# The last network of a fused two-layer program reads the scan's outputs by channels, and its norm's factor is multiplied in behind the gates' products

## The chip, the cores and the metric

The program runs on all 8 cores of one Trainium2 chip, one launch, every core on its own block of 128 tokens (half a sequence), with no exchange between cores. The metric is the device time of the slowest core in microseconds. The execution of a program on the profiler gives for each core the span from its first to its last instruction; the device time lies about 2 us above the span of the slowest core.

## The reference, cut to what matters

```python
x = x + xattn(_layernorm(x), ctx_1024, ...)         # 16 heads
x = x + moe(_layernorm(x), ...)                     # 8 experts, 2 chosen, one shared
x = x + scan(ctx_1024, z=_layernorm(x), ...)        # z has the scan's y multiplied by silu(z)
x = x + ffn(_layernorm(x), gate_w, up_w, down_w, gate_scale, up_scale, down_scale)

def _layernorm(x, eps=1e-05):
    m = jnp.mean(x, axis=-1, keepdims=True)
    v = jnp.var(x, axis=-1, keepdims=True)
    return (x - m) / jnp.sqrt(v + eps)

# scan: y (channels by time) from a state recurrence over 16 states
y = y + D[None, :, None] * u
y = y * silu(z)                                     # z: (B, 256 channels, 256 tokens)
return jnp.swapaxes(y, 1, 2)

# ffn: weights rounded to float8_e4m3 and back, 256 -> 768 -> 256
gate = silu((x @ q8(gate_w)) * gate_scale)
up = (x @ q8(up_w)) * up_scale
return ((gate * up) @ q8(down_w)) * down_scale
```

As z is the normalised x read as (channels, tokens), the product y * silu(z) multiplies channel rows of the scan with token rows of x; its result is transposed and added to x. So the last residual of a core's 128 tokens is x plus the transposes of two 128x128 products, one from x's rows of the core's own block (OWN) and one from those of the other block (OTHER).

## The kernel before

One program is written out by hand for the five engines; semaphores alone order them, and each engine takes its instructions in the order of its own block in the code. There is no planner. The stages are the attention of both token blocks with the scan's pairs in between on VectorE, ScalarE and POOL; the first network (`ITEMS`: ten items, five chunks of weights for the block OTHER, then five for OWN; `gate_up`, `hid_transposes` and `down` on TensorE, `hidden` on VectorE); and then the part that the change is in, the last residual and the last network. In the background of the ten items VectorE rounds the last network's weights (`rounding`, four instructions for each of six parts), and ScalarE and VectorE prepare its down weights raw_down (rows scaled by `scale_rows`, columns by `scale_columns`, which marks `down_ready`).

The end of the kernel, in the order of the work, with the engine of each step:

- TensorE ends the last `down`; it leaves in PSUM bank 0 the residual of the block OWN before the scan's part.
- VectorE, `residual(OWN)` (L982): statistics (L743, L746, L749), from the variance rstd; a copy of the residual into SBUF, xs. POOL raises the variance to the power -0.5 (`inverse_root`, L1064).
- VectorE, `norm_shift` (L753): minus mean times rstd. ScalarE, `z_gate` (L698): silu of the normalised rows. VectorE, `gate_y` (L1000): times the scan's ys, into yz. All of it is done once for OTHER (while TensorE still works on the first network) and once for OWN.
- TensorE (L511, L513): for each half of the channels, xs (by a product with the identity) and the transpose of yz are summed in `channels_of[e]` (banks 0 and 6).
- VectorE, `last_statistics` (L987 to L993): statistics of both halves, copies of them into xs, the variance for POOL's power; then `normalise` (L758) into xn.
- TensorE: xs into bank 0 for the down product's sum (L517), two transposes of xn into bank 1 (L295).
- ScalarE (L726) and VectorE (L1032, L1033, L1035) split the transposed, normalised x into three bf16 parts, x_parts.
- TensorE, `hidden_part` (L528): gate and up products of the three parts with the rounded weights, 72 products of 128x128x128 in bf16. They go into banks 2 to 7, a pair of the six 128-row tiles of the hidden layer in a bank for the gate and one for up. The first part of pairs 0 and 1 goes first; then pair by pair the second and third parts, and for pair 2 all three.
- ScalarE (L729): silu of the gate's sums out of PSUM, scaled by gcoef; VectorE (L1040): times up, a pair at a time.
- TensorE (L545): the down product, six fp32 products on top of xs in bank 0; VectorE (L1042): copy to SBUF; SyncE writes it out.

`keep_clock(n)` (L318) is n fp32 products of the identity with itself; the three numbers of `WARM` say how many stand at three places between these steps. `link` makes VectorE wait for its own last instruction. The last network's overflow check (`overflow_largest`, L889 and L890; `overflow_flag`, L894 and L895) is four small VectorE instructions whose result, nan_flag, ScalarE adds in L726.

VectorE's own order in this stretch is:

```python
norm_shift(OTHER, LN_Z_OTHER); sum_y()
gate_y(OTHER); scale_columns()
residual(OWN, LN_Z_OWN); overflow_largest()
norm_shift(OWN, LN_Z_OWN); overflow_flag()
gate_y(OWN); last_statistics()
normalise(LN_FP8, (OWN,))
```

Of the kernel before, what the change touches and what calls it, by code (L numbers as in the profile page):

```python
# [10 lines left out]
ALU = mybir.AluOpType  # L11
# [3 lines left out]
P = 128  # L15
# [60 lines left out]
WARM = (4, 4, 1)  # L76
# [7 lines left out]
def build_program(nc, x, ctx_t, ctx_seq, wkv, wq, wo, ffn0, ffn1, small, mask, down_scale, bc_rows, out):  # L84
    stack = ExitStack()
    with stack:
# [3 lines left out]
        def sem(name):  # L90
            return stack.enter_context(nc.semaphore(name))
# [67 lines left out]


# [9 lines left out]
        hid1 = ring_flat[:, 0:HID1].rearrange("p (j n) -> p j n", j=J1)  # L170
        round16 = [raw1[k].bitcast(BF16) for k in range(2)]
# [5 lines left out]
        channels_of = [bank[0][:, 0:P], bank[6][:, 0:P]]  # L177

# [4 lines left out]
        def small_(name):  # L183
# [43 lines left out]
        g1_filled, u1_filled, h1_silu, h1_ready, d1_done, out_ready = (  # L227
            sem(n) for n in ("g1_filled", "u1_filled", "h1_silu", "h1_ready", "d1_done", "out_ready"))

        LN_ATT, LN_MOE_OTHER, LN_MOE_OWN, LN_Z_OTHER, LN_Z_OWN, LN_FP8 = range(6)  # L230
        XN_ATT, XN_OTHER, XN_OWN, XN_FP8 = range(4)
# [55 lines left out]
        def _(pe):  # L287
# [254 lines left out]
            pe.wait_ge(down_ready, 2)  # L542
            for j in range(J1):
                pe.wait_ge(h1_ready, j // 2 + 1)
                last = mm(bank[0][:, 0:D], hid1[:, j, :], raw1[2][:, j * D:(j + 1) * D], start=False, stop=j == J1 - 1)  # L545
# [3 lines left out]
        def _(act):  # L549
# [144 lines left out]
            def z_gate(tb):  # L694
                act.wait_ge(z_shift, side(tb))
                if tb == OWN:
                    act.wait_ge(xs_kept, 1)
# [497 lines left out]
```

## Time and profile before

| | us |
|---|---|
| median of 3 runs | 149.18 (148.28 to 149.81) |
| the profiled execution's own time | 147.76 |
| its span on the slowest core (core 2) | 145.8 (all cores 143.7 to 145.8) |
| busy in the span: TensorE, VectorE, ScalarE, POOL | 135.7, 111.9, 75.4, 43.1 |

The granted TensorE clock of every core is 1.00 of full speed. The busy time of TensorE is not a measure of its load, since matmuls overlap and their ends are modelled. The rows below are of core 2. In a timeline row, "x12" says that 12 instructions in a row were merged; an fp32 product shows as two matmul records (the four products of `keep_clock(4)` as x8), a bf16 product as one. "[0.79 <-ACT yz L698]" is the idle time of the engine ahead of the row and what ended it. The share of a mean row says little here: the steps of this stretch run one after the other, and their start times are what is read.

### The profile page before, as it was taken

To read this page: it belongs to the slowest core of one execution; us is meant where nothing else is said; L and a number is where in the kernel's file an instruction comes from. 1 tells how busy PE (TensorE), PEld (TensorE's weight loads), DVE (VectorE), ACT (ScalarE), POOL (GpSimd) and SP (SyncE) were. 2 spreads that over 40 slices of the span, in tenths; PEclk is the share of its full clock that TensorE was granted. 3 is DMA by queue.
4 is the path that set the end of the run, shared out by engine and by line. 5 is a ranking of instruction groups with operands and counts; after the bars stand their busy time and mean duration, and the time that the engine had idled before them with its cause. 6 is when DMAs were issued, how large, how long until landed. Compare 5 with 4: busy or idle time off the path is not lost.

```text
span 145.8 us, 2033 instructions; the slowest of 8 cores (143.7 to 145.8 us)
## 1 busy us (share of the span) xinstructions
PE 135.7 (93%) x644; PEld 100.8 (69%) x644; DVE 111.9 (77%) x284; ACT 75.4 (52%) x191; POOL 43.1 (30%) x36
## 2 busy tenths in 40 slices
PE   6994999998799999999999999999999999988892
PEld 5862678456486868686685786577777777866791
DVE  0476537996979698999993778799799999886331
ACT  3034567949949696959598621234627222211330
POOL 2100000009341625439419969250500001002000
PEclk9999999999999999999999999999999999999999
DMA  3889915899990299537999800000000000000001
GB/s 97 162 120 368 332 56 119 107 363 297 341 406 30 18 229 353 227 21 103 87 257 316 367 29 0 0 0 0 2 4 0 0 0 0 0 2 0 4 0 36
DMA packets 4652, 17.70 MB, mean 121 GB/s; under 512 B 514, under 2 KB 1698, under 8 KB 3746
## 3 DMA queue, kind: packets, MB, share of 16 engines
q1 hardware_dynamic: 4352, 17.24, 42.9%
q10 hardware_dynamic: 290, 0.33, 0.9%
q8 instruction: 5, 0.08, 0.2%
q14 instruction: 5, 0.04, 0.1%
HBM read 17.42 MB, written 0.16 MB: 121 GB/s over the span
## 4 chain that ended last, share of the span: by engine, by line
PE 45%; DVE 16%; DMA 13%; POOL 10%; ACT 7%; issue 5%; SPq 1%; POOLq 0%; DVEq 0%
PE bank L461 13%; PE bank L482 7%; DMA c_rows<-bc_rows 7%; DMA w<-in_wkv 7%; POOL ring L1076 5%; PE bank L355 4%; DVE dtu L798 4%; PE bank L343 4%; POOL ypair L1089 3%; PE bank L528 3%; DVE ring L810 3%; PE bank L389 3%; PE bank L472 2%; PE bank L379 2%; DVE prob L836 2%
## 5 line engine op out<-in xcount | busy, mean ns | idle before, releaser
L1076 POOL TENSOR_TENSOR ring<-dtu,b_rows 128x1024 f32<-128x1024 f32 x8 | 22.9, 2865 | 34.7 <-DVE dtu L804 26.4
L810 DVE TENSOR_TENSOR_SCAN ring<-da,ring 128x1024 f32<-128x1024 f32 x8 | 24.1, 3012 | 3.4 <-POOL ring L1076 3.4
L461 PE MATMUL bank<-w,xnt 128*128 128x352 f32 x80 | 25.2, 460 | 0.0
L609 ACT ACTIVATE prob<-prob,s_min 128x256 f32<-128x256 f32 x32 | 15.9, 497 | 10.7 <-DVE s_min L836 10.7
L461 PEld LDWEIGHTS bank<-w,xnt 128*128 128x128 f32 x80 | 15.0, 189 | 7.0
L558 ACT ACTIVATE pt<-bank 128x512 f32<-128x512 f32 (+1 forms) x26 | 13.5, 551 | 10.8 <-PE bank L472 10.8
L389 PE MATMUL bank<-wo_sb,ot 128*128 128x256 f32 x64 | 15.8, 388 | 0.9 <-ACT ot L558 0.9
L355 PE MATMUL bank<-kt,qt 128*128 128x256 f32 x64 | 15.2, 380 | 0.8 <-ACT kt L558 0.8
L379 PE MATMUL bank<-pt,vv 128*128 128x512 f32 x32 | 15.2, 598 | 0.5 <-ACT pt L558 0.5
L1089 POOL TENSOR_TENSOR ypair<-ypair,ring 128x512 f32<-128x512 f32 x7 | 11.1, 1580 | 15.6 <-DVE ring L817 15.0
L602 ACT ACTIVATE da<-dtt,acoef 128x255 f32<-128x255 f32 x32 | 14.3, 499 | 2.0 <-DVE dtu L804 2.0
L343 PE MATMUL bank<-xnt,wq_sb 128*128 128x256 f32 x64 | 15.2, 381 | 0.0
L836 DVE CUSTOM_DVE_ANT_0 prob<-bank,mask_bias 128x256 f32<-128x256 f32 x32 | 12.0, 419 | 3.3 <-PE bank L355 3.0
L482 PE MATMUL bank<-w,pt 128*128 128x256 f32 (+1 forms) x60 | 14.5, 379 | 0.0
L1064 POOL TENSOR_TENSOR rstd<-rstd,neg_half 128x1 f32<-128x1 f32 (+1 forms) x6 | 3.8, 639 | 35.7 <-DVE rstd L749 33.1
L389 PEld LDWEIGHTS bank<-wo_sb,ot 128*128 128x128 f32 x64 | 11.5, 190 | 3.9 <-ACT ot L558 1.6
L355 PEld LDWEIGHTS bank<-kt,qt 128*128 128x128 f32 x64 | 12.0, 190 | 2.7 <-issue 1.2
L343 PEld LDWEIGHTS bank<-xnt,wq_sb 128*128 128x128 f32 x64 | 12.1, 190 | 1.9 <-issue 0.3
L686 ACT ACTIVATE prob<-bank 128x352 f32<-128x352 f32 x10 | 4.6, 464 | 14.7 <-PE bank L461 14.7
L482 PEld LDWEIGHTS bank<-w,pt 128*128 128x128 f32 (+1 forms) x60 | 10.7, 190 | 1.1
L849 DVE TENSOR_SCALAR prob<-prob,s_inv 128x256 f32<-128x256 f32 x32 | 11.0, 406 | 0.3
L369 PEld LDWEIGHTS bank<-sm,prob 128*128 128x128 f32 x64 | 7.3, 141 | 4.8 <-issue 3.2
(147 smaller groups left out, 199.8 us busy)
## 6 DMA issues: line engine op xcount, KB each, us to landing
w<-in_ffn SPq DMA_DIRECT2D x5, 1088.0 KB, 13.7
b_rows<-bc_rows SPq DMA_DIRECT2D x4, 512.0 KB, 6.3
wo_sb<-in_wo SPq DMA_DIRECT2D x1, 2048.0 KB, 16.2
wq_sb<-in_wq SPq DMA_DIRECT2D x1, 1024.0 KB, 11.5
c_rows<-bc_rows SPq DMA_DIRECT2D x4, 256.0 KB, 9.3
wq_sb<-in_wq SPq DMA_DIRECT2D x1, 768.0 KB, 11.9
raw_down<-in_ffn SPq DMA_DIRECT2D x1, 768.0 KB, 16.3
raw_gate<-in_ffn SPq DMA_DIRECT2D x1, 768.0 KB, 17.0
```

Of the source, the lines that this page charges most:

```text
L343: last = mm(bank[2][:, h * T:(h + 1) * T], wq_sb[:, half, d, w], xnt[:, d, :], start=d == 0, stop=d == DB - 1)
L355: last = mm(bank[3 + h][:, tb * T:(tb + 1) * T], qt[:, g % 2, h, tb * P:(tb + 1) * P], kt[:, g, :], start=True, stop=True)
L379: last = mm(bank[7][:, :], vv[:, s, g * P:(g + 1) * P], pt[:, g % 2, s, :, :].rearrange("p h t -> p (h t)"), start=s == 0, stop=s == ST - 1)
L389: last = mm(sums[tb][:, 0:D], ot[:, g, h, tb * P:(tb + 1) * P], wo_sb[:, 2 * g + h, :], start=g == 0 and h == 0, stop=g == G - 1 and h == 1)
L461: last = mm(bank[2 + 2 * n + m % 2][:, 0:CH], xnt[:, d, tb * P:(tb + 1) * P], w0[k][:, at:at + CH], start=d == 0, stop=d == DB - 1)
L482: last = mm(sums[tb][:, 0:D], hidt[0:rows, m % HT, n, :], w0[k][0:rows, DOWN_AT + n * D:DOWN_AT + (n + 1) * D], start=m == ITEMS_OF[tb][0] ...
L602: nc.scalar.activation(da[:, p % 2, i, e, 1:T], dtt[:, e, 1:T], ACT.Exp, scale=acoef[:, e, v:v + 1]).then_inc(da_ready, 1)
L609: last = nc.scalar.activation(p, p, ACT.Exp, bias=s_min[:, i:i + 1], scale=-1.0, accum_out=s_sum[:, i:i + 1])
L810: v_.tensor_tensor_scan(chained, da[:, p % 2, :, :, :].rearrange("p n e l -> p (n e l)"), chained, 0.0, ALU.mult, ALU.add).then_inc(scanne ...
L836: last = v_.tensor_tensor_reduce(out=prob[:, g % PR, h, tb, :], in0=bank[3 + h][:, tb * T:(tb + 1) * T], in1=mask_bias[:, :], scale=-(floa ...
L1076: gp.tensor_tensor(ring[:, p % 2, :, :, :], dtu[:, :, :].unsqueeze(1).to_broadcast([P, 2, ET, T]), b_rows[:, at:at + 2, :].unsqueeze(2).to ...
L1089: gp.tensor_tensor(ypair[:, :, :, :], ypair[:, :, :, :], ring[:, p % 2, :, :, T - P:T], ALU.add).then_inc(y_added, 1)
```

## The change

The residual of the block OWN is stored centred (`xs_c`, minus its mean) instead of copied. The last network's input is summed by TensorE directly with the channels on the partitions, in bank 7 (`centred`): the scan's products yz are multiplied by constant 128x128 blocks, `centre[0]` = identity minus 1/256 and `centre[1]` = -1/256, which takes the mean over the 256 channels away, and xs_c is transposed by the identity. The normalised rows xn, their two transposes and the product with the identity ahead of the down product are gone. ScalarE and VectorE make the three bf16 parts from the centred, not yet normalised x. The factor of the norm (one for each token, and tokens are now along the free dimension of the gate's and up's sums) is spread over the partitions by one TensorE product (`inv_diag` times `centre[1]`), copied to SBUF by ScalarE (`inv_rows`), and multiplied into the gate's sums on VectorE before the silu. The up's sums aren't scaled: for them the factor is applied to the down product's result, in the last VectorE instruction, which also adds xs. `scale_columns` is called half by half, the overflow check moves ahead of gate_y(OTHER), `norm_shift(OWN)` goes, and `WARM` is (2, 1), two places with three products in all. POOL makes the two constant blocks early on. The diff, cut to its core (names of new tiles and semaphores are left out):

```diff
-WARM = (4, 4, 1)
+WARM = (2, 1)
...
+        LAST = OTHER
+        centred, inv_spread = bank[7][:, 0:D], bank[1][:, D:D + P]
...
+            pe.wait_ge(centre_ready, 1)
+            pe.wait_ge(yz_ready, side(OTHER))
+            for e in BOTH:
+                mm(centred[:, e * P:(e + 1) * P], centre[e != OTHER][:, :], yz[:, OTHER, :], start=e == OWN, stop=False)
+            mm(channels_of[OTHER], yz[:, OTHER, :], ident, start=True, stop=False)
             keep_clock(WARM[0])
-            pe.wait_ge(xs_kept, 1)
-            for e in (OTHER, OWN):
-                channels = channels_of[e]
-                mm(channels, ident, xs[:, OWN, e * P:(e + 1) * P], start=True, stop=False)
-                pe.wait_ge(yz_ready, side(e))
-                mm(channels, yz[:, e, :], ident, start=False, stop=True).then_inc(yt_filled, 1)
-
+            pe.wait_ge(xs_centred, 1)
+            for e in BOTH:
+                mm(centred[:, e * P:(e + 1) * P], xs_c[:, e * P:(e + 1) * P], ident, start=False, stop=False)
+            mm(channels_of[OTHER], ident, xs_c[:, P:D], start=False, stop=True).then_inc(yt_filled, 1)
+            mm(channels_of[OWN], ident, xs_c[:, 0:P], start=True, stop=False)
+            pe.wait_ge(yz_ready, side(OWN))
+            for e in BOTH:
+                last = mm(centred[:, e * P:(e + 1) * P], centre[e != OWN][:, :], yz[:, OWN, :], start=False, stop=e == OTHER)
+            last.then_inc(xt_filled, 1)
+            mm(channels_of[OWN], yz[:, OWN, :], ident, start=False, stop=True).then_inc(yt_filled, 1)
             keep_clock(WARM[1])
-            pe.wait_ge(xs_kept, 3)
-            mm(bank[0][:, 0:D], ident, xs[:, OWN, :], start=True, stop=False)
-            ln_transpose(XN_FP8, misc, (OWN,))
-            keep_clock(WARM[2])
...
+                if pair == 2 and i == 0:
+                    pe.wait_ge(xs_kept, 2)
+                    pe.wait_ge(x_middle, 1)
...
+                if pair == 0:
+                    pe.wait_ge(diag_ready, 1)
+                    mm(inv_spread, centre[1][:, :], inv_diag[:, :], start=True, stop=True).then_inc(inv_spread_done, 1)
...
# ScalarE
+                    act.wait_ge(xs_centred, 1)
+                    act.wait_ge(rstd_ready, LN_Z_OWN + 1)
+                    nc.scalar.activation(yz[:, tb, :], xs_c[:, 0:P], ACT.Silu, scale=rstd[:, tb:tb + 1]).then_inc(z_silu, 1)
...
-            nc.scalar.activation(x_parts[0][:, :, :], misc[:, 0:D].rearrange("p (d t) -> p d t", d=DB), ACT.Identity, bias=nan_flag[:, 0:1]).then_inc(xt_ready, 1)
+            nc.scalar.activation(x_parts[0][:, :, :], centred.rearrange("p (d t) -> p d t", d=DB), ACT.Identity, bias=nan_flag[:, 0:1]).then_inc(xt_ready, 1)
+            act.wait_ge(inv_spread_done, 1)
+            copy(inv_rows, inv_spread).then_inc(inv_ready, 1)
             for j in range(J1):
-                act.wait_ge(g1_filled, j // 2 + 1)
-                nc.scalar.activation(hid1[:, j, :], tile1(0, j), ACT.Silu, scale=gcoef[:, j:j + 1]).then_inc(h1_silu, 1)
+                act.wait_ge(g1_scaled, j // 2 + 1)
+                nc.scalar.activation(hid1[:, j, :], gated1[:, j, :], ACT.Silu, scale=gcoef[:, j:j + 1]).then_inc(h1_silu, 1)
...
# VectorE
-                    v_.tensor_copy(xs[:, OWN, :], sums[OWN][:, 0:D]).then_inc(xs_kept, 1)
+                    v_.tensor_scalar(xs_c[:, :], sums[OWN][:, 0:D], mv[:, OWN, 0:1], None, ALU.subtract).then_inc(xs_centred, 1)
+
+            def channels(e):
+                dve.wait_ge(yt_filled, side(e))
+                last = v_.bn_stats(bn[:, e, :], channels_of[e])
+                if e == OWN:
+                    link(last)
+                    link(v_.bn_aggr(mv[:, LAST, :], bn[:, :, :].rearrange("p a n -> p (a n)")))
+                    v_.tensor_scalar(rstd[:, LAST:LAST + 1], mv[:, LAST, 1:2], EPS, None, ALU.add).then_inc(mv_ready, 1)
+                v_.tensor_scalar(xs[:, OWN, e * P:(e + 1) * P], channels_of[e], mv[:, OWN, 0:1], None, ALU.add).then_inc(xs_kept, 1)
...
+            overflow_largest()
+            overflow_flag()
             gate_y(OTHER)
-            scale_columns()
-
+            scale_columns(0)
             residual(OWN, LN_Z_OWN)
-            overflow_largest()
-            norm_shift(OWN, LN_Z_OWN)
-            overflow_flag()
+            channels(OTHER)
             gate_y(OWN)
-            last_statistics()
-            normalise(LN_FP8, (OWN,))
+            channels(OWN)
...
+            dve.wait_ge(rstd_ready, LN_FP8 + 1)
+            v_.tensor_scalar(inv_diag[:, :], ident, rstd[:, LAST:LAST + 1], -float(D), ALU.mult, ALU.mult).then_inc(diag_ready, 1)
+            scale_columns(1)
+
+            def gate_scaled(pair):
+                dve.wait_ge(g1_filled, pair + 1)
+                v_.tensor_tensor(gated1[:, 2 * pair:2 * pair + 2, :], tile1(0, 2 * pair, 2).rearrange("p (j t) -> p j t", j=2),
+                                 inv_rows.unsqueeze(1).to_broadcast([P, 2, P]), ALU.mult).then_inc(g1_scaled, 1)
...
+            dve.wait_ge(inv_ready, 1)
+            gate_scaled(0)
+            gate_scaled(1)
+            gate_times_up(0)
+            gate_times_up(1)
+            gate_scaled(2)
+            gate_times_up(2)
             dve.wait_ge(d1_done, 1)
-            v_.tensor_copy(xs[:, OWN, :], bank[0][:, 0:D]).then_inc(out_ready, 1)
+            v_.scalar_tensor_tensor(xs[:, OWN, :], bank[0][:, 0:D], rstd[:, LAST:LAST + 1], xs[:, OWN, :], ALU.mult, ALU.add).then_inc(out_ready, 1)
...
# POOL, behind inverse_root(LN_ATT, ...)
+            gp.memset(centre[1][:, :], -1.0 / D)
+            pool.wait_ge(early_in, 16)
+            gp.tensor_scalar(centre[0][:, :], ident, 1.0 / D, None, ALU.subtract).then_inc(centre_ready, 1)
```

`gate_times_up` is the loop body of before (L1037 to L1040) for one pair.

## Rows read from the trace of the kernel before

**Rows 1.** timeline of TensorE, slowest core: start us, us, engine, line, operation [idle before]

```profile
12.32 1.10 PE L308 MATMUL bank<-ctx,w 128*128 128x256 f32 x4 [1.08 <-DMA w<-in_wkv]
...
126.86 2.76 PE L482 MATMUL bank<-w,pt 128*128 128x256 f32 x12
129.46 1.05 PE L318 MATMUL bank<-sm 128*128 128x128 f32 x8
131.20 0.49 PE L511 MATMUL bank<-xs,sm 128*128 128x128 f32 x2 [0.68 <-DVE xs L982]
131.52 0.39 PE L513 MATMUL bank<-sm,yz 128*128 128x128 f32 x2
...
132.69 0.49 PE L513 MATMUL bank<-sm,yz 128*128 128x128 f32 x2 [0.55 <-DVE yz L1000]
...
136.24 0.38 PE L528 MATMUL bank<-qt,raw_gate 128*128 128x128 bf16 x4 [0.43 <-ACT qt L726]
...
140.32 2.81 PE L545 MATMUL bank<-raw_down,ring 128*128 128x256 f32 x12
```

**Rows 2.** timeline of VectorE, slowest core, last 18 us

```profile
128.04 0.29 DVE L1000 TENSOR_TENSOR yz<-yz,ys 128x128 f32<-128x128 f32 x1 [0.79 <-ACT yz L698]
128.25 1.82 DVE L883 TENSOR_TENSOR raw_down<-raw_down,dscale 128x768 f32<-128x768 f32 x2
129.98 0.42 DVE L743 BATCH_NORM_STATS2 bn<-bank 128x6 f32<-128x256 f32 x1
...
130.73 0.41 DVE L982 COPY xs<-bank 128x256 f32<-128x256 f32 x1
131.06 0.16 DVE L889 TENSOR_SCALAR largest<-largest 128x4 f32<-128x4 f32 x1
...
132.34 0.29 DVE L1000 TENSOR_TENSOR yz<-yz,ys 128x128 f32<-128x128 f32 x1 [0.38 <-ACT yz L698]
...
133.21 0.30 DVE L990 BATCH_NORM_STATS2 bn<-bank 128x6 f32<-128x128 f32 x1 [0.18 <-PE bank L513]
133.55 0.21 DVE L991 BATCH_NORM_AGGREGATE mv<-bn 128x2 f32<-128x12 f32 x1
133.79 0.15 DVE L992 TENSOR_SCALAR rstd<-mv 128x1 f32<-128x1 f32 x1
133.86 0.28 DVE L993 COPY xs<-bank 128x128 f32<-128x128 f32 x1
...
136.13 0.43 DVE L1032 TENSOR_TENSOR qt<-bank,qt 128x256 f32<-128x256 f32 x1 [1.04 <-ACT qt L726]
136.59 0.29 DVE L1033 CAST qt<-qt 128x256 bf16<-128x256 f32 x1
136.92 0.43 DVE L1035 TENSOR_TENSOR qt<-qt 128x256 bf16<-128x256 f32 x1
...
140.59 0.42 DVE L1040 TENSOR_TENSOR ring<-ring,bank 128x256 f32<-128x256 f32 x1 [0.78 <-PE bank L528]
143.16 0.42 DVE L1042 COPY xs<-bank 128x256 f32<-128x256 f32 x1 [2.15 <-PE bank L545]
```

**Rows 3.** timeline of ScalarE, slowest core, last 18 us

```profile
131.75 0.49 ACT L698 ACTIVATE yz<-xs,shift,rstd 128x128 f32<-128x128 f32 x1 [3.81 <-DVE shift L753]
135.62 0.47 ACT L726 ACTIVATE qt<-bank,nan_flag 128x256 bf16<-128x256 f32 x1 [3.38 <-PE bank L295]
```

**Rows 4.** timeline of POOL, slowest core, last 18 us

```profile
134.02 0.55 POOL L1064 TENSOR_TENSOR rstd<-rstd,neg_half 128x1 f32<-128x1 f32 x1 [2.58 <-DVE rstd L992]
```

**Rows 5.** ScalarE's groups by shape: line, operation, count | busy us, mean ns | idle

```profile
L729 ACT ACTIVATE ring<-bank,gcoef 128x128 f32<-128x128 f32 x6 | 1.9, 364 | 2.5 <-PE bank L528 2.5
...
L592 ACT ACTIVATE ys<-uu,dhalf 128x128 f32<-128x128 f32 x2 | 0.7, 406 | 0.0
```

**Rows 6.** the page's busy tenths of POOL in 40 slices

```profile
POOL 2100000009341625439419969250500001002000
```

**Rows 7.** stretch of 4 us: busy us of each engine, then granted clock, DMA share, GB/s

```profile
12.00:16.00 4.00, 2.91 (x12) 2.12 (x12) 2.12 (x8) 1.02 (x3) 0.00 (x0) 1.00 1.05 412
```

More of the change, by code:

```diff
@@ L158, in build_program @@
         nan_flag = sb("nan_flag", [P, 1])
+        centre = [sb("centre_own", [P, P]), sb("centre_other", [P, P])]
+        xs_c = sb("xs_c", [P, D])
+        inv_diag = sb("inv_diag", [P, P])
         HID, HT = 4, 2
@@ L170, in build_program @@
         hid1 = ring_flat[:, 0:HID1].rearrange("p (j n) -> p j n", j=J1)
+        gated1 = ring_flat[:, HID1:2 * HID1].rearrange("p (j n) -> p j n", j=J1)
+        inv_rows = ring_flat[:, 2 * HID1:2 * HID1 + P]
         round16 = [raw1[k].bitcast(BF16) for k in range(2)]
@@ L540, in _ @@
                         hidden_part(pair, n, i)
-            pe.wait_ge(down_ready, 2)
+                if pair == 0:
+                    pe.wait_ge(diag_ready, 1)
+                    mm(inv_spread, centre[1][:, :], inv_diag[:, :], start=True, stop=True).then_inc(inv_spread_done, 1)
             for j in range(J1):
+                if j % (J1 // 2) == 0:
+                    pe.wait_ge(down_ready, 1 + j // (J1 // 2))
                 pe.wait_ge(h1_ready, j // 2 + 1)
-                last = mm(bank[0][:, 0:D], hid1[:, j, :], raw1[2][:, j * D:(j + 1) * D], start=False, stop=j == J1 - 1)
+                last = mm(bank[0][:, 0:D], hid1[:, j, :], raw1[2][:, j * D:(j + 1) * D], start=j == 0, stop=j == J1 - 1)
             last.then_inc(d1_done, 1)
@@ L694, in z_gate @@
             def z_gate(tb):
-                act.wait_ge(z_shift, side(tb))
-                if tb == OWN:
-                    act.wait_ge(xs_kept, 1)
-                nc.scalar.activation(yz[:, tb, :], xs[:, tb, 0:P], ACT.Silu, scale=rstd[:, tb:tb + 1], bias=shift[:, tb:tb + 1]).then_inc(z_silu, 1)
+                if tb == OTHER:
+                    act.wait_ge(z_shift, 1)
+                    nc.scalar.activation(yz[:, tb, :], xs[:, tb, 0:P], ACT.Silu, scale=rstd[:, tb:tb + 1], bias=shift[:, tb:tb + 1]).then_inc(z_silu, 1)
+                else:
+                    act.wait_ge(xs_centred, 1)
+                    act.wait_ge(rstd_ready, LN_Z_OWN + 1)
+                    nc.scalar.activation(yz[:, tb, :], xs_c[:, 0:P], ACT.Silu, scale=rstd[:, tb:tb + 1]).then_inc(z_silu, 1)
             def scale_rows(half):
@@ L877, in mark_overflow, with scale_columns @@
                 link(v_.scalar_tensor_tensor(w, nan_part[half], 0.0, w, ALU.mult, ALU.add))
-            def scale_columns():
-                dve.wait_ge(dsc_in, 16)
-                for half in range(2):
-                    w = raw1[2][:, half * PART1 // 2:(half + 1) * PART1 // 2].rearrange("p (j d) -> p j d", d=D)
-                    v_.tensor_tensor(w, w, dscale[:, :].unsqueeze(1).to_broadcast([P, J1 // 2, D]), ALU.mult).then_inc(down_ready, 1)
+            def scale_columns(half):
+                if half == 0:
+                    dve.wait_ge(dsc_in, 16)
+                w = raw1[2][:, half * PART1 // 2:(half + 1) * PART1 // 2].rearrange("p (j d) -> p j d", d=D)
+                v_.tensor_tensor(w, w, dscale[:, :].unsqueeze(1).to_broadcast([P, J1 // 2, D]), ALU.mult).then_inc(down_ready, 1)
             def overflow_largest():
@@ L1113, in _ @@
             inverse_root(LN_Z_OWN, OWN, OWN)
-            inverse_root(LN_FP8, OWN, OWN)
+            inverse_root(LN_FP8, LAST, LAST)
 def kernel(x, ctx_1024, mask_BxS2_bf1, L0_xattn_Wq, L0_xattn_Wk, L0_xattn_Wv, L0_xattn_Wo, L0_ffn_gate_w, L0_ffn_w_gate,
```

25 lines of the change are left out of this document (9 added, 16 removed).

## The prediction

> **What bounds the kernel now.** I read the chain of waits first (it ends in the last network on TensorE and in one VectorE copy), then the timelines of the engines over the last 20 us on the slowest core, then the groups of instructions by shape for prices. TensorE works without a pause up to the last down product of the block's first network, which ends at 126.86 + 2.76 = 129.62 us; from there to the start of the last network's products at 136.24 it mostly waits for others [rows 1]. The reader should follow one thread there. The residual's statistics start at 129.98, not at 129.65, because VectorE is still scaling raw_down [rows 2]. The copy xs ends at 131.14 and TensorE follows at 131.20; the second gate product yz ends at 132.63 and TensorE follows at 132.69 [rows 1, 2]. Then come the last statistics (133.21 to 133.94), the power on POOL (to 134.57), the normalised rows, their transposes, and ScalarE's first bf16 part at 135.62 [rows 2 to 4]. The products take 4.08 us, the down product 2.81, and the last copy starts at 143.16 [rows 1, 2]. So this stretch is latency bound, and only its end is TensorE bound. The new code meets the old one up to 129.62, so I price the difference in the start of the last VectorE instruction, 143.16; behind it nothing changes but its operation, and a three-operand VectorE instruction with 256 columns of PSUM took 0.42 us, as the copy did [rows 2]. The profiled execution took 147.76 us with a span of 145.8.
>
> **Prices of hand-overs, from the same rows.** TensorE end to VectorE 0.03 (143.13 to 143.16); VectorE end to TensorE 0.06; ScalarE to VectorE 0.04 (136.09 to 136.13), to TensorE 0.15 (to 136.24); an fp32 product of 128 columns is a pair of records: the next one starts 0.32 later after a pause (131.20 to 131.52), in a stream 0.22 after it ((1.05 - 0.16)/4 with the fillers), and it ends 0.39 after its start [rows 1 to 3].
>
> **Residual and centring.** The check for overflow (four instructions of about 0.16) moves ahead of gate_y(OTHER), which stands after 0.79 us of idle time: free, and covered by the wait for ScalarE's gate. scale_columns is halved, so 0.91 of its 1.82 us is gone from in front of the residual; VectorE is free at 129.17 and the residual starts at 129.65, **0.33 earlier** [rows 2]. xs_c (a subtraction in place of the copy, 0.41 as before) ends at 130.81, TensorE starts on it at 130.87. What TensorE is given before that (three products and two fillers, 5 x 0.22 = 1.1 us from 129.46) is over at 130.6, so it costs nothing; without that cover it would delay xs_c. Its three products start at 130.87, 131.19 and 131.41, and the third ends at 131.80.
>
> **A new wait in front of the gate.** channels(OTHER) now stands on VectorE's queue ahead of gate_y(OWN). Its wait ends at 131.83; statistics and addition take 0.41 before the next can start (0.30 and 0.28, each overlapping the next by 0.08), so gate_y(OWN) runs 132.24 to 132.53. ScalarE's gate (power done at 131.11, gate at 131.22 to 131.7) would have let it run at about 131.8: of a gain of 0.5 only 0.10 is left. TensorE then starts at 132.59: products at 132.59, 132.91 and 133.13; the centred bank is complete at 133.30, the channels at 133.52.
>
> **The norm leaves the way to the products.** Before, ScalarE's first part started at 135.62 [rows 3]; now it waits only for the centred bank: 133.32. **2.30 us earlier**, and the products start at 133.94, not 136.24. The four fillers between cost nothing, as TensorE waits anyway.
>
> **What is late next: the statistics stand in front of x_left.** On VectorE the last statistics run 133.55, 133.89, 134.13, the addition at 134.20; x_left could start at 133.83 but starts at 134.41, then the cast at 134.87 and the third part at 135.20, ending 135.63 (spacings 0.46 and 0.33, length 0.43) [rows 2]. TensorE finishes the first 16 products (16 of 72 in 4.01 us: 0.89) at 134.83, waits for the cast until 135.21 and for the third part until 135.68: 0.63 of pause, against 0.07 before. Pair 0 ends at 136.35.
>
> **The norm's factor comes back in.** The new fp32 product (0.22) runs at 136.35 and ends at 136.74; the diagonal is ready by 135.9 and costs nothing, the power on POOL (0.55) ends at 134.94, long before [rows 4]. ScalarE's copy of it: 0.36, taken from ScalarE's 128 columns out of PSUM [rows 5]; SBUF's 0.41 is the other bound. inv_rows at 137.13. scale_columns(1) runs 135.8 to 136.7 under this wait. The products end at 136.57 + 56 x 0.0557 = 138.80 (before 140.32).
>
> **The gates' round trip becomes three hops.** Before: silu out of PSUM, times up. Now: times inv_rows on VectorE (not in the trace; nearest is VectorE's 256 columns out of PSUM with an SBUF operand, 0.42; ends 0.29 and 0.54, a factor from the 128-column product and one from it plus half), then silu out of SBUF (the trace has 0.406 against 0.364 out of PSUM [rows 5]; a pair then takes 0.70 and the next starts 0.60 after it), then times up (0.42). In order: scaled(0) 137.16, scaled(1) 137.50, silu pairs 137.62 and 138.22, up(0) 138.35, up(1) 138.95, scaled(2) 139.29 to 139.71, silus 139.76 to 140.46, up(2) 140.49 to 140.91. The down product starts at 138.83 and after four of six products (0.44 each, 2.66/6) would be at 140.60, but must wait for up(2) until 140.97; two products with a restart (0.1) end at 142.1, the last VectorE instruction starts at 142.13.
>
> By the Trainium skill, VectorE: DVE Perf Modes, section on the TRN2 errata, a VectorE read out of PSUM carries a longer fixed part than one out of SBUF (120 cycles against 58), which would speak against three more PSUM reads. VectorE's 256 columns took 0.42 us out of PSUM and 128 columns out of SBUF 0.29 [rows 2], which leaves 0.13 for 128 columns and nothing for the memory. By the page's formula (an estimate from it) the three would take 0.39 each, and the end would come some 0.1 us earlier.
>
> **Sum:** +0.33 (residual), +0.10 - 0.33 (gate), +2.20 (no power, normalise, transposes), -0.56 (pause for x_left), -0.22 (extra product), -0.49 (the down product starts 0.03 late, waits 0.37 and restarts with 0.1) is **1.0 us earlier** (142.13 against 143.16). On the profiled execution that is 146.7; the median of the runs shown, 149.18, is 1.4 above it, so I predict 148.1. Two POOL instructions are new early on, where POOL is idle from slice 3 to slice 9 [rows 6]: nothing. All cores run this stretch with the same shapes, so the slowest core gets the gain whole.
>
> **Bounds.** scaled twice on the thread: -0.26 to +0.24; silus at 0.364 or at the 0.49 with two pointers: -0.2 to +0.25; the copy 0 to +0.05. But the end can't come before TensorE's own stream: 138.83 + 2.66 + 0.18 = 141.67, 1.5 us earlier. So 0.5 to 1.5 us of gain.
>
> **Rivals.**
> (a) The hand-overs of the gates are shorter than priced, and the down product never waits: for it speaks that only 0.37 us have to be saved over seven hops; against it that all prices are measured ones. 1.5 us, 147.7. Chance 0.22.
> (b) The gain goes in VectorE's queue: channels(OTHER) waits longer, or the three hops cost 0.1 more each. 0.5 us or less is left: 148.7 to 149.2. Chance 0.12.
> (c) Slower: TensorE's clock falls. The fillers go from nine to three, and TensorE pauses 0.8 us (131.80 to 132.59), then twice before 135.7. If the granted clock were at the lower level from 133.94 on, the products would take 8.0 and not 4.0, the down product 5.3 and not 2.7, the extra one 0.2 more: the end at about 147.9, 4.8 later, 154.0. Each us of products at half speed adds one, so it decides once about a fifth of that stretch (1.4 of 6.9 us, the gain and the 0.37 of slack) is at half speed. Against it: the clock is 1.00 in a stretch that begins in a pause of 1.08 us [rows 1, 7], and the new pauses are shorter; real products take the fillers' place. Chance 0.05. The Trainium skill, TensorE: Matmul & The Clock Gate, Part 1, says that idle time halves the clock, and Part 4 that transposes don't count as work; by the second the lost transposes would be no loss. No row here shows a fall.
> (d) The forecast, 148.1, with 0.61.
>
> **How the numbers follow.** The bounds give 147.7 to 148.7; the runs of before spread from 0.9 below to 0.6 above their median, which widens it, with (a) and (b), to 147.0 to 149.2. One per cent, what a measurement can tell, is 1.49 us: 147.69. (a) lies on it, half of it counts as faster, and the scatter brings a quarter of (d): 0.11 + 0.16, 0.27. Slower by 1%: (c) and a little of (b): 0.07. Within: 0.66.
>
> **What would show it.** After: residual right behind the down product; gate_y(OWN) released by channels(OTHER), not by ScalarE; ScalarE's first part 2.3 us earlier; a pause of 0.4 and one of 0.25 on TensorE behind 16 products; a wait of the down product for the last h1; clock 1.00 throughout. Wrong if x_left isn't late, if the down product doesn't wait, or if a stretch has a lower clock.

## The result, and the profile after

The changed kernel ran in 148.81 us (median of 20 runs, 146.6 to 150.65), the kernel before in 149.18 (20 runs); the ratio is 0.9942, with a 95% interval of 0.9915 to 0.9969, which is 0.87 us of 149.18. (The ratio leaves out the executions in which half of the chip ran slower at a lower clock, or whose time lay more than 1.5% above the kernel's fastest, so it is not the ratio of the two medians.) The forecast was 148.1, a gain of 1.0 us. The interval excludes 1, so the kernel is faster; but the gain is below the 1% that the prediction took as the least that a measurement can tell, which was the outcome to which it gave the most (0.66). The profiled execution took 147.33 us with a span of 145.2 on its slowest core, core 6; the granted clock of every core was 0.999 or 1.000.

One number carries the comparison: the **distance** from the modelled end of the last down product of the first network to the start of the last VectorE instruction. Before, it was 13.54 us on the slowest core, and 13.52 to 13.54 on all eight; after, it was 12.63 to 12.64 on all eight. So the stretch in which the change lies became 0.90 us shorter, and its last instruction took 0.48 and not 0.42. What lies ahead of it differs from core to core and run to run by 2 us and more, with nothing of the change in it.

TensorE of the changed kernel, core 6, a timeline (start us, us, engine, line, operation, idle time before it and what ended it):

```profile
127.22 2.76 PE L493 MATMUL bank<-w,pt 128*128 128x256 f32 x12
...
131.31 0.71 PE L527 MATMUL bank<-sm,xs_c 128*128 128x128 f32 x4 [0.20 <-DVE xs_c L1012]
...
133.08 0.49 PE L532 MATMUL bank<-yz,centre_own 128*128 128x128 f32 x2 [0.62 <-DVE yz L1028]
...
134.45 0.38 PE L548 MATMUL bank<-qt,raw_gate 128*128 128x128 bf16 x4 [0.21 <-ACT qt L754]
...
135.76 0.86 PE L548 MATMUL bank<-qt,raw_gate 128*128 128x128 bf16 x8 [0.26 <-DVE qt L1060]
136.46 0.61 PE L548 MATMUL bank<-qt,raw_up 128*128 128x128 bf16 x8
136.90 0.44 PE L564 MATMUL bank<-inv_diag,centre_other 128*128 128x128 f32 x2
...
139.44 3.14 PE L570 MATMUL bank<-raw_down,ring 128*128 128x256 f32 x12
```

The last down product ends at 127.22 + 2.76 = 129.98. The centred rows are taken up at 131.31 and the scan's second gate product at 133.08. The products of the last network start at 134.45, 4.47 behind the down product, against 6.62 before (136.24 - 129.62 [rows 1]). Then there are two pauses that were hardly there before: 135.76 is the start of the second part of pair 0, with 0.26 of idle shown, and its eight products take 0.86, the next eight 0.61. In the kernel before the same eight took 0.67, with no idle time shown ahead of them (core 2):

```profile
137.13 0.67 PE L528 MATMUL bank<-qt,raw_gate 128*128 128x128 bf16 x8
```

The down product takes 3.14 us, not 2.81 [rows 1]: 0.33 of that is a wait inside it.

VectorE of the same core:

```profile
130.02 0.43 DVE L773 BATCH_NORM_STATS2 bn<-bank 128x6 f32<-128x256 f32 x1 [0.47 <-PE bank L493]
...
130.78 0.47 DVE L1012 TENSOR_SCALAR xs_c<-bank,mv 128x256 f32<-128x256 f32 x1
132.28 0.30 DVE L1017 BATCH_NORM_STATS2 bn<-bank 128x6 f32<-128x128 f32 x1 [1.03 <-PE bank L528]
132.50 0.33 DVE L1022 TENSOR_SCALAR xs<-bank,mv 128x128 f32<-128x128 f32 x1
132.75 0.28 DVE L1028 TENSOR_TENSOR yz<-yz,ys 128x128 f32<-128x128 f32 x1
134.06 0.30 DVE L1017 BATCH_NORM_STATS2 bn<-bank 128x6 f32<-128x128 f32 x1 [1.03 <-PE bank L534]
134.39 0.21 DVE L1020 BATCH_NORM_AGGREGATE mv<-bn 128x2 f32<-128x12 f32 x1
...
134.70 0.34 DVE L1022 TENSOR_SCALAR xs<-bank,mv 128x128 f32<-128x128 f32 x1
134.96 0.41 DVE L1059 TENSOR_TENSOR qt<-bank,qt 128x256 f32<-128x256 f32 x1
...
137.69 0.76 DVE L1070 TENSOR_TENSOR ring<-bank,ring 128x256 f32<-128x256 f32 x2 [0.46 <-ACT ring L583]
...
139.46 0.42 DVE L1078 TENSOR_TENSOR ring<-ring,bank 128x256 f32<-128x256 f32 x1 [0.17 <-ACT ring L759]
139.80 0.42 DVE L1070 TENSOR_TENSOR ring<-bank,ring 128x256 f32<-128x256 f32 x1
140.98 0.42 DVE L1078 TENSOR_TENSOR ring<-ring,bank 128x256 f32<-128x256 f32 x1 [0.76 <-ACT ring L759]
142.62 0.48 DVE L1089 SCALAR_TENSOR_TENSOR xs<-bank,rstd,xs 128x256 f32<-128x256 f32 x1 [1.22 <-PE bank L570]
```

ScalarE of the same core:

```profile
131.58 0.40 ACT L726 ACTIVATE yz<-xs_c,rstd 128x128 f32<-128x128 f32 x1 [3.29 <-POOL rstd L1111]
133.83 0.47 ACT L754 ACTIVATE qt<-bank,nan_flag 128x256 bf16<-128x256 f32 x1 [1.85 <-PE bank L532]
137.38 0.28 ACT L583 ACTIVATE ring<-bank 128x128 f32<-128x128 f32 x1 [3.07 <-PE bank L564]
...
140.25 0.69 ACT L759 ACTIVATE ring<-ring,gcoef 128x128 f32<-128x128 f32 x2 [0.82 <-DVE ring L1070]
```

Three things are to be seen. First, the gate on ScalarE is done at 131.58 + 0.40 = 131.98, but VectorE multiplies it only at 132.75, since the statistics of the first half (132.28) and the addition (132.50) stand ahead of it on the queue; before, it followed ScalarE by 0.10 [rows 2, 3]. Second, ScalarE's first part is ready at 134.30, but x_left starts at 134.96, behind the statistics and the second addition; before, VectorE took it up 0.04 after ScalarE [rows 2]. Third, the last pair is multiplied by the factor at 139.80, behind the pair before it (139.46), its silus follow at 140.25, and the product with up at 140.98; TensorE has been at the down product since 139.44.

The three stretches of TensorE on this core (busy us of PE, PEld, DVE, ACT and POOL with counts, then the granted clock, the DMA's share, GB/s):

```profile
129.98:134.45 4.47, 3.44 (x28) 2.90 (x26) 2.27 (x9) 0.88 (x2) 0.55 (x1) 1.00 0.00 0
134.45:139.44 4.99, 4.67 (x74) 4.30 (x75) 3.85 (x11) 1.55 (x5) 0.55 (x1) 1.00 0.02 3
139.44:142.60 3.16, 3.10 (x15) 2.09 (x12) 1.18 (x3) 0.69 (x2) 0.00 (x0) 1.00 0.00 0
```

The clock is 1.00 from the down product to the end, although the fillers went from nine to three.

### The profile page after: what moved, and what is told of

Same layout as the page of the kernel before. It is cut to its first block, busy times and chain, and to the rows that moved or that the text cites. A ratio compares the mean times of both kernels' runs of the same rounds, so it can differ in the third digit from the quotient of the medians.

```text
span 145.2 us, 2037 instructions; the slowest of 8 cores (143.6 to 145.2 us)
## 1 busy us (share of the span) xinstructions
PE 135.2 (93%) x642; PEld 100.4 (69%) x642; DVE 113.2 (78%) x286; ACT 75.6 (52%) x192; POOL 43.7 (30%) x38
## 4 chain that ended last, share of the span: by engine, by line
PE 45%; DVE 17%; DMA 14%; POOL 10%; ACT 7%; issue 3%; SPq 1%; ACTq 0%; DVEq 0%; POOLq 0%
PE bank L472 13%; PE bank L493 9%; DMA w<-in_wkv 7%; DMA c_rows<-bc_rows 7%; POOL ring L1123 5%; PE bank L366 4%; DVE dtu L828 4%; PE bank L354 4%; POOL ypair L1136 3%; DVE ring L840 3%; PE bank L400 3%; PE bank L483 2%; PE bank L390 2%; DVE prob L866 2%; DVE prob L879 2%
## 5 line engine op out<-in xcount | busy, mean ns | idle before, releaser
L583 ACT ACTIVATE pt<-bank 128x512 f32<-128x512 f32 (+1 forms) x26 | 13.5, 550 | 10.9 <-PE bank L483 10.8
L711 ACT ACTIVATE prob<-bank 128x352 f32<-128x352 f32 x10 | 4.6, 463 | 14.7 <-PE bank L472 14.7
```

## The experiments

All differ from the changed kernel by the edit shown, except the two that name the kernel before. Distances are given for all eight cores of an execution. In all but one kernel (the kernel before without fillers) they agree to 0.03 us, so a difference of 0.3 us can be read from one profiled execution, where a ratio is known to 0.3% at best. Where a ratio is given, it comes from several timed executions; of the other versions there is one execution each, and they are read by the distance alone.

**The changed kernel again.** Its ratio on this chip is the reference for those of the gate's order and of all three orders, which were timed there too.

> The changed kernel again, on the same chip as the next three. In its trace the last VectorE instruction starts 12.64 us after the last down product of the first network ends (kernel before: 13.54), and the profiled lengths should repeat to 0.05 us. Theory (latency chain): 12.6. Time 0.994 of the kernel before, within 0.003.

Measured: distance 12.63 to 12.64 on all cores; ratio 0.9965 (0.9921 to 1.0009). The distance repeats to 0.01 us, though this execution had a span of 147.0 us. That span has another cause, told at the end of this section.

**The gate ahead of the statistics.**

```diff
-            channels(OTHER)
             gate_y(OWN)
+            channels(OTHER)
```

> One edit: gate_y(OWN) stands ahead of channels(OTHER) on VectorE. Theory: the statistics ahead of the gate hold up all that follows, so ScalarE now releases the gate (0.04 after its silu), the second gate product runs 0.7 us earlier, and the whole rest with it: distance from the last down product to the last VectorE instruction 11.95 us instead of 12.64, time 0.990 of the kernel before. Rival (the wait was covered by POOL's power or by TensorE's own stream): the distance stays above 12.4.

Measured: distance 11.98 to 11.99, ratio 0.9866 (0.9827 to 0.9904). VectorE, core 3 of this run:

```profile
131.11 0.29 DVE L1028 TENSOR_TENSOR yz<-yz,ys 128x128 f32<-128x128 f32 x1 [0.84 <-ACT yz L726]
131.31 0.29 DVE L1017 BATCH_NORM_STATS2 bn<-bank 128x6 f32<-128x128 f32 x1
```

The gate product is released by ScalarE again, and the statistics of the first half come behind it. The distance fell by 0.65 us, all of which the change had put there: a wait of its own making took nearly three quarters as much as the whole change gained (0.65 against 0.90). The rival, that POOL's power or TensorE's stream covers the wait, falls.

**The last pair's factor ahead of the second pair's product.**

```diff
             gate_times_up(0)
-            gate_times_up(1)
             gate_scaled(2)
+            gate_times_up(1)
```

> One edit: gate_scaled(2) stands ahead of gate_times_up(1). Theory: the down product waited for the last pair, because that pair's factor stood behind another pair's product on VectorE; the last silus run 0.55 us earlier, the down product runs without a pause, 2.81 us from its start at 9.46, distance 12.3 instead of 12.64. Rival (TensorE's stream sets the end and its pause is made by the profile's model): 12.6, with the pause still shown.

Measured: distance 12.31 to 12.33. ScalarE and then TensorE, core 3 of this run:

```profile
138.37 0.69 ACT L759 ACTIVATE ring<-ring,gcoef 128x128 f32<-128x128 f32 x2 [0.24 <-DVE ring L1070]
```

```profile
138.15 2.83 PE L570 MATMUL bank<-raw_down,ring 128*128 128x256 f32 x12
```

ScalarE waits 0.24 us for the last pair, not 0.82, and the down product's twelve records take 2.83 us, not 3.14. The 0.31 us is the wait inside the down product, as the prediction placed it. The pause was real, not one of the profile's model.

**The addition into xs behind the bf16 parts.** `channels(OWN)` leaves its addition out, and it is called later (the part of the edit that matters):

```diff
+            keep_channels(OWN)
             dve.wait_ge(rstd_ready, LN_FP8 + 1)
             v_.tensor_scalar(inv_diag[:, :], ident, rstd[:, LAST:LAST + 1], -float(D), ALU.mult, ALU.mult).then_inc(diag_ready, 1)
```

> One edit: the addition into xs of the second half stands behind the third bf16 part, not ahead of x_left. Theory: x_left was late by this and by the statistics; it starts 0.26 us earlier, TensorE's two pauses shrink by as much, distance from the last down product to the last VectorE instruction 12.4 us instead of 12.64. Rival: the factor's product on TensorE, not x_left, holds the gates; then 12.6.

Measured: distance 12.37 to 12.38, 0.26 less, as expected; the products end 0.26 earlier as well (the down product starts 9.20 after the last one of the first network, not 9.46). So the lateness of x_left lies on the way, and the factor's product is not what holds the gates.

**All three orders together.**

> Three edits of order on VectorE, nothing else: gate_y(OWN) ahead of channels(OTHER); the addition into xs of the second half behind the third bf16 part instead of ahead of x_left; gate_scaled(2) ahead of gate_times_up(1). Theory: all three waits lie on the same chain, one behind another, so their prices add: 0.69 + 0.26 + 0.35 = 1.3 us, distance 11.3, time 0.985 of the kernel before. Rival: they overlap, as TensorE's products become the bound after the first; then 11.9 or more.

Measured: distance 11.41 to 11.43, ratio 0.9842 (0.9755 to 0.9928). The three prices of 0.65, 0.31 and 0.26 add to 1.22, and the distance fell by 1.21: they add, as waits on one chain do. No second bound appeared. The interval of the ratio is wide (it rests on three of seven executions) and overlaps that of order_gate and, by a little, that of the changed kernel again. So what separates these versions from each other is shown by the distance alone.

**The same again, on another chip.**

> The three edits of order again, to compare with the next run on the same chip. Distance from the last down product to the last VectorE instruction 11.42 us; a clean core's span 143.0; about one core in eight with its clock at 0.988 and a span 2.8 longer, as in the runs before.

Measured: distance 11.41 to 11.42, ratio 0.9844 (0.9747 to 0.9942). On both chips this version, which only reorders VectorE's queue, is 1.6% faster than the kernel before, where the change alone gave 0.6%. That it is also faster than the changed kernel is shown by the distance (11.42 against 12.63), as the intervals of the two ratios overlap.

**The factor left out of the gate.** The spreading product, the copy and the three multiplications are taken out, and the silu reads PSUM, so the gate lacks the norm's factor and the output is not the reference's. The diff shows ScalarE's part:

```diff
-                act.wait_ge(g1_scaled, j // 2 + 1)
-                nc.scalar.activation(hid1[:, j, :], gated1[:, j, :], ACT.Silu, scale=gcoef[:, j:j + 1]).then_inc(h1_silu, 1)
+                act.wait_ge(g1_filled, j // 2 + 1)
+                nc.scalar.activation(hid1[:, j, :], tile1(0, j), ACT.Silu, scale=gcoef[:, j:j + 1]).then_inc(h1_silu, 1)
```

> The norm's factor is left out of the gate's sums: no spreading product, no copy, no multiplication; silu reads PSUM as before the change. Its output is not the reference's. Theory: this is the price of bringing the factor back in. The products end 0.28 us earlier and the down product never waits, so the distance is 12.0 us instead of 12.64. Rival (b) of the prediction, round trip dearer than priced: 11.7 or less.

Measured: distance 11.99 to 12.00, and a down product of 2.81 us. Bringing the factor back in costs 0.64 us: 0.31 for the product on TensorE (the down product starts at 9.15, not 9.46) and 0.33 for the wait inside the down product. Rival (b) of the prediction, a dearer round trip, falls.

**Both halves of scale_columns ahead of the residual again.**

```diff
             scale_columns(0)
+            scale_columns(1)
             residual(OWN, LN_Z_OWN)
```

> Both halves of scale_columns stand ahead of the residual again, all else as changed. Theory: VectorE is free 0.4 us after the last down product, the residual and all behind it start 0.4 later; distance 13.0 instead of 12.64. Rival: the residual's start is hidden behind another wait, 12.6.

Measured: distance 12.93 to 12.95, 0.31 more. The step is worth 0.31, as VectorE's queue says (priced at 0.33); my 0.4 for the way back counted the end of an instruction, where the next one starts 0.08 before it.

**The kernel before, with that part of the change alone.** `scale_columns(1)` stands behind the third bf16 part.

> The kernel before with one part of the change alone: the second half of scale_columns stands behind the third bf16 part, no longer ahead of the residual. Theory: the residual starts 0.33 us earlier and everything hangs on it, so the distance from the last down product to the last VectorE instruction is 13.2 instead of 13.54. Rival: another wait hides it, 13.5.

Measured: distance 13.22 to 13.24, 0.31 less than 13.54. Done alone or undone alone, this part gives the same 0.31 us; so the remaining 0.6 us of the gain come from the rest of the change together: the way by channels, and the moved overflow check, the fillers and the new order that came with it. These were not run one by one, except the fillers, which the next run takes.

**No fillers in the changed kernel.**

```diff
-WARM = (2, 1)
+WARM = (0, 0)
```

> The three fillers of the last stretch are gone. Theory: they run while TensorE waits anyway; distance 12.64, clock 1.00. Rival (c): the clock falls to the lower level for the products, distance above 15 and clock below 0.98.

Measured: distance 12.62 to 12.65 and clock 1.00 in this stretch on all cores. TensorE, core 7 of this run:

```profile
132.89 0.71 PE L527 MATMUL bank<-sm,xs_c 128*128 128x128 f32 x4 [0.65 <-DVE xs_c L1012]
...
134.66 0.49 PE L532 MATMUL bank<-yz,centre_own 128*128 128x128 f32 x2 [0.61 <-DVE yz L1028]
...
136.03 0.38 PE L548 MATMUL bank<-qt,raw_gate 128*128 128x128 bf16 x4 [0.43 <-ACT qt L754]
```

The pauses are 0.65, 0.61 and 0.43 us (a fourth, of 0.25, follows behind 16 products), and the clock does not fall. In the changed kernel the three fillers do nothing that this run shows.

**No fillers in the kernel before.**

```diff
-WARM = (4, 4, 1)
+WARM = (0, 0, 0)
```

> The kernel before without its nine fillers of the last stretch. Theory: they held nothing up and held no clock, distance 13.54, clock 1.00 there. Rival (c): the clock falls in the last stretch, distance above 15.

Measured: the expectation was wrong, and the rival right. Cores 2 to 5 had a lower clock from about 40 us on (0.81 in the stretch from 60 to 120 us), so only cores 0, 1, 6 and 7, which had 1.00 up to the last stretch, are read; their distances are 16.2, 16.1, 15.3 and 14.7 instead of 13.5. TensorE of core 1, and then its stretches:

```profile
132.19 0.49 PE L511 MATMUL bank<-xs,sm 128*128 128x128 f32 x2 [1.57 <-DVE xs L982]
...
133.68 0.49 PE L513 MATMUL bank<-sm,yz 128*128 128x128 f32 x2 [0.55 <-DVE yz L1000]
135.19 0.89 PE L517 MATMUL bank<-xs,sm 128*128 128x256 f32 x2 [1.02 <-DVE xs L993]
...
137.48 0.59 PE L528 MATMUL bank<-qt,raw_gate 128*128 128x128 bf16 x4 [0.66 <-ACT qt L726]
```

```profile
133.00:135.00 2.00, 0.61 (x4) 0.30 (x2) 1.42 (x7) 0.23 (x1) 0.00 (x0) 1.00 0.00 0
135.00:137.50 2.50, 1.60 (x5) 0.64 (x6) 0.68 (x3) 0.47 (x1) 0.55 (x1) 0.61 0.00 0
137.50:141.00 3.50, 3.50 (x34) 3.50 (x35) 1.01 (x3) 0.62 (x2) 0.00 (x0) 0.50 0.02 5
141.00:144.00 3.00, 3.00 (x42) 3.00 (x40) 0.84 (x2) 1.25 (x4) 0.00 (x0) 0.77 0.00 0
```

The pauses are 1.57, 0.55, 1.02 and 0.66 us, the same on all four cores to 0.01. On this core the granted clock is at its lower level, half, from about 135.5, behind the third pause, to about 142.4: the first products come 0.38 to 0.43 us apart per four, not 0.22. It rises again within the products (0.77 in the stretch from 141.00), too late. The fall came at a different point on each core: on cores 0 and 7 it also stands behind the pause of 1.02 us, on core 6 ahead of it, behind 1.57 and 0.55 (there the clock is 0.57 in the stretch from 132.00 to 133.00). On none did the pause of 0.66 us bring it. Cores 2 to 5 went from 0.81 to 0.50 there too. No other profiled execution has a fall in this stretch. So the nine fillers of the kernel before were what kept it at full speed, and they were worth 1.2 to 2.7 us. That the changed kernel could drop them because real work and shorter waits stand in their place is my reading: no run separates the two. That it holds its clock with none at all is what the run above shows, and I had not known it.

**Fillers near the start.** The execution of "the changed kernel again" had a core with clock 0.988. Its TensorE timeline near the start, and the stretch from 14 to 18 us:

```profile
12.69 1.10 PE L319 MATMUL bank<-ctx,w 128*128 128x256 f32 x4 [1.90 <-DMA w<-in_wkv]
14.57 3.63 PE L366 MATMUL bank<-kt,qt 128*128 128x256 f32 x8 [0.78 <-ACT kt L583]
```

```profile
14.00:18.00 4.00, 3.43 (x8) 2.52 (x8) 1.20 (x5) 1.26 (x4) 0.00 (x0) 0.57 1.00 322
```

TensorE waits 1.90 us for the attention's weights, then runs 1.1 us, waits 0.78 us for ScalarE, and works at half speed to 18 us: the eight products at 14.57 take 3.63 us, against 1.97 in the kernel before, on its profiled core [rows 1 has that core's pause of 1.08 us, rows 7 its clock of 1.00]. Cores with this mark had spans some 2.7 us above the others (median 146.8 against 144.1; in the kernel before 147.6 against 145.0). Since the slowest of eight cores is the time, one such core decides it: of the 32 executions of the changed kernel 22 had at least one, and in each of these it was the slowest.

The waits alone don't settle whether the clock falls. Of the 104 cores in the profiled executions of this document (without the run below), 23 waited 1.4 us or more for these weights before the pause of 0.78; on 10 of them the clock fell here (waits of 1.41 to 2.35 us), on 13 it stayed at 1.00 (waits of 1.42 to 2.09). On the other 81, with shorter waits, it never fell here. One of the 13, core 5 of "all three orders together":

```profile
13.17 1.10 PE L319 MATMUL bank<-ctx,w 128*128 128x256 f32 x4 [1.96 <-DMA w<-in_wkv]
15.05 1.97 PE L366 MATMUL bank<-kt,qt 128*128 128x256 f32 x8 [0.78 <-ACT kt L583]
```

```profile
14.00:18.00 4.00, 3.22 (x15) 1.89 (x13) 2.12 (x12) 1.90 (x6) 0.00 (x0) 1.00 0.91 321
```

So a late transfer of the weights goes with the fall but is not enough for it; what decides on such a core stays open. The fix tried:

```diff
+            hold_clock(4)
             pe.wait_ge(ctx_in, 16)
             fill(0)
+            hold_clock(3)
```

(`hold_clock` is `keep_clock` into another bank, on top of the three orders.)

> The three edits of order, and seven products of the identity near the start: four ahead of fill(0), where TensorE waits for the first attention weights, three between fill(0) and scores(0), where it waits 0.78 us for ScalarE's copy. Theory: the cores with clock 0.988 are those whose weights come late; a pause of 1.9 us and one of 0.78 put the clock at half from 14.7 to 18 us of the span, and that costs 2 us and more. With the fillers, low cores become 2 in 100 or fewer, a clean core's span grows by 0.3 at most, and the median time falls by about 1 us against the run without them. Rival: the clock falls for another reason (the DMA's load); then low cores stay about one in eight.

Measured: a miss. Ratio 0.9843 (0.9771 to 0.9914), the same as without (0.9844); cores with a clock of 0.97 to 0.99 were 3 of 48, against 5 of 44 (without cores at 0.86), which is too few to tell; and the median span of the cores above 0.995 rose from 142.9 to 144.0, 1.1 us and not 0.3. TensorE of one of the three, and the stretch in which it ran at half speed:

```profile
8.90 0.66 PE L306 MATMUL bank<-sm,xn 128*128 128x128 f32 x4 [1.21 <-DVE xn L794]
...
10.33 2.81 PE L358 MATMUL bank<-xnt,wq_sb 128*128 128x256 f32 x8 [0.15 <-ACT xnt L589]
```

```profile
12.00:14.00 2.00, 2.00 (x8) 1.74 (x7) 1.81 (x5) 0.60 (x1) 0.00 (x0) 0.50 0.90 341
```

Here the fall stands behind a different wait, 1.21 us for the first normalised rows, and no filler stood there; the eight products behind the next short wait took 2.81 us, where the kernel before took 1.97 to 1.99 for them. Again the wait is not enough by itself: core 5 of "the kernel before, with that part of the change alone" waited 1.27 us at the same place and kept a clock of 1.00. Where the arrival of data varies by a microsecond, fillers at one fixed place didn't cover it, and on a core whose data are there they are 0.22 us each of work on its path. Whether they can be placed so as to gain stays open.

Over the runs on the first chips (without the last four kernels), the median span of cores with a clock of 0.995 or more was 145.0 for the kernel before, 144.1 for the changed one, 143.5 with the gate's order and 143.0 with all three: steps of 0.9, 0.6 and 0.5, close to what the distances give (0.90, 0.65, 0.56), now from over 40 cores each.

## Why the prediction held, point by point

The time and, in the main, the mechanism came out as forecast. Single sizes were off by up to 0.15 us, in both directions, so that part of the closeness of the sum is that they cancel. That the clock held without the old fillers was forecast on evidence that proved too thin.

- **Residual 0.33 earlier:** 0.31, by adding the part alone and by taking it alone away. Right.
- **A new wait ahead of the gate:** predicted, gate_y(OWN) at 2.62 us behind the down product; it ran at 2.77. The 0.15 is in the main one kind of term that I mis-sized: I gave the centring subtraction and the addition the lengths of the copies that they replace, 0.41 and 0.28 [rows 2]. With the mean as a per-partition operand and PSUM as the source they took 0.47 and 0.33, and each delays its successor by as much (0.06 and 0.05); the rest is a few hundredths of hand-overs. Up to the start of the products, forecast at 4.32 behind the down product and measured at 4.47, nothing gives this 0.15 back.
- **ScalarE's first part 2.30 earlier:** 2.15 (3.85 behind the down product, against 6.00), the same 0.15.
- **x_left late behind the statistics:** predicted 0.58 us behind the point at which it could start, measured 0.63 (134.96 against 134.33). The two pauses of TensorE came as described, 0.42 from start to start (the one before it would have let the next start at about 135.34) and 0.25 (0.86 against 0.61).
- **The norm's factor:** its product held TensorE for 0.28 us and not 0.22 (136.90 to 137.18); the copy took 0.28 and not 0.36, for which I had taken a silu's row. The two terms about cancel.
- **The gates' three hops:** from the first multiplication to the end of the last product with up predicted 3.75 us (137.16 to 140.91), measured 3.71 (137.69 to 141.40). The nearest rows (0.42 for 256 columns, 0.406 for a silu out of SBUF) were the right ones: 0.42 and, for a pair, 0.69.
- **The down product waits 0.37 and restarts with 0.1:** the term was too large by 0.13: measured 0.33 together (3.14 against 2.81). The down product started 0.25 later than forecast and so waited less; its end hangs on the last product with up, so this changes nothing in the sum.
- **The last instruction:** 0.48 and not 0.42. The three-operand instruction with a pointer is dearer than the copy; I had called the difference nothing.
- **Sum:** 12.51 predicted, 12.64 measured for the distance; a gain of 1.03 against 0.90, and with the last instruction 0.84. The ratio gives 0.87. The median of all 20 runs, 148.81, lies 0.7 above the forecast of 148.1 although the gain is right to 0.2: in 12 of the 20 at least one core had a lower clock near the start (median 149.15), in the other eight none had (147.58). I had taken the 1.4 us between the profiled execution and the median as scatter, without a term for these cores.
- **The rule on PSUM reads** (the Trainium skill, VectorE: DVE Perf Modes, on the TRN2 errata): by the formula 0.39 us for each of the three; they took 0.42, as the row said. But the two one-source instructions with a per-partition operand did take longer out of PSUM (0.47 and 0.33) than the copies whose lengths I gave them.
- **Rival (c)** was given 0.05 and did not come. What I held against it, that real products take the fillers' place, fits what happened, but the evidence that I named, one pause of 1.08 us at clock 1.00, was thinner than I took it for: in the kernel before without its fillers, pauses of 1.57, 0.55 and 1.02 us one behind the other ended in a clock of half. The prediction's sentence that the fillers between cost nothing was right; a sentence that they do nothing would have been wrong, and for the kernel before I did expect just that in the experiment.

Behind such pauses the clock fell from 1.00 to 0.50, at the start and at the end, but not behind all of them. On the page's rule that idle time halves the clock (the Trainium skill, TensorE: Matmul & The Clock Gate, Part 1), the traces agree as to the two levels and the direction. The rule on transposes (Part 4 of the same page) isn't tested by a run here.

## What to carry to other kernels

When a change takes a long step out of a chain, read the queue of each engine again for what now stands ahead of the critical instruction. Here three pieces of off-path work (statistics, an addition, another pair's product) stood in front of it by habit of the old order, and moving them gave 1.21 us more, without one instruction less. And measure such a change as a distance between two events in the trace: it repeated to 0.01 us from one execution to the next on eight cores, where the time of the whole program scattered by 2 us and more. And before fillers are called idle, take them out in a run: in the changed kernel nothing happened, in the kernel before the clock fell.

## What the runs showed of the hardware

- Pauses well under 2 us can end in half of TensorE's clock, and no single length of a pause told in these traces whether they would. At the end of the kernel, full speed held through pauses of 0.65, 0.61 and 0.43 us (the changed kernel without fillers, eight cores) and was lost behind 1.57 and 0.55 us, or these and 1.02, on all four cores read (the kernel before without fillers), at a cost of 1.2 to 2.7 us. Near the start, waits of 1.41 to 2.35 us followed by one of 0.78 ended in half the clock on 10 cores, and waits of 1.42 to 2.09 with the same 0.78 behind them left it at 1.00 on 13.
- How many cores have that fall varies from set to set: a clock of about 0.988 was shown by 16 of 160 cores of the changed kernel in one set of executions and by 18 of 96 in another, and by 13 of 192 of the kernel before on the same chip as the second set. In each of the ten such cores of the profiled executions, and in one with 0.977, the fall stood near the start (the kernel before without fillers left out). In every timed execution of the two kernels in these three sets that had such a core, it was the slowest, so this is a good part of the scatter of the time, and it hides gains of half a per cent.
- A VectorE instruction with one tensor out of PSUM and a per-partition operand took 0.47 us for 256 columns and 0.33 to 0.34 for 128, where the copy without such an operand took 0.41 and 0.28 [rows 2]. A sum with one tensor out of PSUM, one out of SBUF and such an operand took 0.48 for 256 columns.
- An instruction on VectorE that needs nothing from the one ahead of it starts about 0.08 us before that one's shown end (132.50 behind one that ends at 132.58, 132.75 behind one that ends at 132.83), and one that waits for it 0.03 behind (134.39 behind 134.36). So a row's length overstates what moving it saves: the moved half of scale_columns is 0.95 us long, takes 0.87 from start to start, and cost 0.31, as VectorE would have been idle for the rest.
